# Attention maxima half a batch ahead of the scores, placed by quarters, with copies straight between SBUF tiles

### Which function is being tuned?

```python
x = x + 0.5 * ffn0(layernorm(x))      # 8 experts, the best 2 of each token, sigmoid gates
x = x + attn0(layernorm(x))           # the block of the change
x = x + 0.5 * ffn0(layernorm(x))
x = x + 0.5 * ffn1(layernorm(x))      # low rank, gelu
x = x + attn1(layernorm(x))           # one head, causal
x = x + 0.5 * ffn1(layernorm(x))

def attn0(x):                         # b, t, d = x.shape
    qkv = (x @ w_qkv).reshape(b, t, 3, 16, 8)
    q, k, v = [transpose(qkv[:, :, i], (0, 2, 1, 3)) for i in range(3)]
    q, k = apply_rope(q, cos, sin), apply_rope(k, cos, sin)
    scores = einsum('bhqd,bhkd->bhqk', q, k) / sqrt(8)
    out = einsum('bhqk,bhkd->bhqd', softmax(scores), v)
    return transpose(out, (0, 2, 1, 3)).reshape(b, t, d) @ w_out + b_out
```

### Which lines change?

The maxima of a batch are computed in the second half of the batch before it and in its own first half, and are turned, negated and placed in quarters of 8 pairs. Queries, keys and maxima are copied from the SBUF tiles where they are made straight into qx and kx; the copies of a whole batch start once the scores that read the same buffer are done. The negation and the copy of the values go from VectorE to ScalarE; the work at fixed steps gets other steps, and the combination, statistics, choice, positions and gates on VectorE are split into smaller groups.

```diff
-    M_B, V, XT, Q, QR, K, KR = 1, 3, 7, 11, 15, 19, 23
-    NORM = (27, 29, 32, 35)
-    M_A, BACK, PROJECT = 38, 41, 45
-    TAKE, COMBINE, STATISTICS, NORMALISE = 1, 41, 45, 53
-    ROUTE_STATISTICS, ROUTE_NORMALISE, ROUTE_XT, LOGITS, COUNT, EXPONENT = 50, 57, 59, 62, 25, 5
+    LAG = PAIRS // 2
+    QUARTER = PAIRS // 4
+    COUNT, NORM, BACK, PROJECT, V, ROUTE_XT, LOGITS = 1, (7, 10, 13, 16), 21, 24, 28, 38, 41
+    XT, Q, QR, K, KR = 45, 48, 51, 56, 59
+    TURN = (54, 4, 19, 35)
+    POSITIONS, GATES, CHOICE = (2, 4, 6), (9, 12, 15), (42, 44, 46, 47, 50, 53, 54)
+    ROUTE_STATISTICS, ROUTE_NORMALISE, EXPONENT = (27, 29), 33, 5
+    TAKE, COMBINE, STATISTICS, NORMALISE = 1, (18, 20, 22, 23), (30, 32), 36
...
-        row_max = sb("row_max", [P, 2, 2, HALF, NT])
-        neg_max = [sb(f"neg_max{k}", [32, P], F32R) for k in range(2)]
+        row_max = sb("row_max", [P, 4, 2, 2, NT])
+        neg_max = [sb(f"neg_max{q}", [16, P], F32R) for q in range(4)]
...
+        def maximum_in(t, n):
+
+            now, nxt = t.after(0), t.after(1)
+            if nxt and nxt.u == 0:
+                return (nxt, n) if n < LAG else None
+            if n < LAG:
+                return (now, n + LAG) if now else None
+            return (nxt, n - LAG) if nxt else None
+
+        ALONE, LAST = LAG, B * PAIRS - LAG
+
         def max_turn(at, n):
 
-            return n if at.u == 0 else PAIRS + 2 * PAIRS * (at.u - 1) + 2 * n
+            i = at.u * PAIRS + n
+            return i if i < ALONE else ALONE + 2 * (i - ALONE) + 1
 
         def score_turn(at, n):
-            return PAIRS + 2 * PAIRS * at.u + (n if at.u == B - 1 else 2 * n + 1)
+            i = at.u * PAIRS + n
+            return ALONE + (2 * i + 0 if i < LAST else LAST + i)
 
...
-                def place_max(at, half):
-                    sp.wait_ge(m_negated, at.u * 2 + half + 1)
-
-                    sp.dma_start(max_spilled[at.par, half].rearrange("a s i q -> (a s i) q"),
-                                 neg_max[half][:].bitcast(F32)).then_inc(max_spill_done[half], 16)
-                    sp.wait_ge(max_spill_done[half], 16 * (at.u + 1))
+                def place_max(at, q):
+                    sp.wait_ge(m_negated, at.u * 4 + q + 1)
                     for par in range(2):
                         row = 64 * par + MAX_ROW
-                        sp.dma_start(qx[at.par][row:row + 1, half * HALF:(half + 1) * HALF, :].bitcast(F32),
-                                     max_spilled[at.par, half, par].rearrange("s i q -> s (i q)").unsqueeze(0)
-                                     ).then_inc(m_placed[at.par][half], 16)
-
-                def spill(at):
-
-
-                    for n in range(2):
-                        sp.wait_ge(lo_done, at.u * 2 + n + 1)
-
-                        for half in range(2):
-                            sp.wait_ge(expanded[at.par][half], EXPANDS * at.pair)
-                        for part, source in enumerate((hi[n], lo[n], hi[n])[:2 + n]):
-                            sp.dma_start(spilled[at.par, n, :, part].rearrange("a d s t -> a (d s) t"),
-                                         source[:].bitcast(F32)).then_inc(spill_done[at.par], 16)
-
-                def expand(at, half):
-                    if isinstance(at.u, int) and at.u == 0:
-
+                        sp.dma_start(qx[at.par][row:row + 1, 2 * q:2 * q + 2, :].bitcast(F32),
+                                     neg_max[q][8 * par:8 * par + 8, :].bitcast(F32)).then_inc(m_placed[at.par][q], 16)
+
+                def expand(at):
+
+                    if at.u == 0:
                         sp.wait_ge(set_up, 1)
-                    if isinstance(at.u, int) and at.u == 1:
+                    if at.u == 1:
                         sp.wait_ge(q_filled, 2)
-                    slots = slice(half * HALF, (half + 1) * HALF)
-                    for n, wide in ((0, qx), (1, kx)):
-                        for par in range(2):
-                            for pair in range(2):
-                                to = 64 * par + 2 * DH * pair
-                                start = pair if n else 0
-                                sp.dma_start(wide[at.par][to:to + 2 * DH, slots, :].bitcast(F32),
-                                             spilled[at.par, n, par, start:start + 2, :, slots, :]
-                                             .rearrange("l d s t -> (l d) s t")).then_inc(expanded[at.par][half], 16)
-
                     sp.wait_ge(k_filled, 1)
                     for par in range(2):
                         row = 64 * par + MAX_ROW
-                        sp.dma_start(qx[at.par][row:row + 1, slots, :].bitcast(F32),
-                                     kx[0][MAX_ROW + 1:MAX_ROW + 2, 0:HALF, :].bitcast(F32)).then_inc(expanded[at.par][half], 16)
-
-                def iteration(t):
+                        sp.dma_start(qx[at.par][row:row + 1, :, :].bitcast(F32),
+                                     kx[0][MAX_ROW + 1:MAX_ROW + 2, :, :].bitcast(F32)).then_inc(expanded[at.par], 16)
+                    for n, wide in ((0, qx), (1, kx)):
+                        sp.wait_ge(lo_done, at.u * 2 + n + 1)
+                        parts = (hi[n], lo[n], lo[n], hi[n]) if n else (hi[n], lo[n], hi[n], lo[n])
+                        for par in range(2):
+                            for part, source in enumerate(parts):
+                                to = 64 * par + DH * part
+                                sp.dma_start(wide[at.par][to:to + DH, :, :].bitcast(F32),
+                                             source[64 * par:64 * par + 64, :].bitcast(F32)).then_inc(expanded[at.par], 16)
+
+                def iteration(t):
+                    if at := t.after(0):
+                        place_max(at, 1)
+                    if at := t.after(1):
+
+                        if prev := t.after(-1):
+                            sp.wait_ge(score_done, (prev.u + 1) * PAIRS)
+                        expand(at)
+                    if at := t.after(0):
+                        place_max(at, 2)
+                    if at := t.after(-1):
+                        sp.wait_ge(y_done[at.par], at.pair + 1)
+                        sp.dma_start(dst_v[at.u], y[at.par][:]).then_inc(y_stored[at.par], 16)
+                    if at := t.after(0):
+
+                        sp.wait_ge(y_done[at.par], at.pair)
+                        sp.wait_ge(kept[at.par], 16 * (at.pair + 1))
+                        sp.dma_start(res[at.par][:], src_v[at.u]).then_inc(res_loaded[at.par], 16)
                     if at := t.after(4):
                         norm.load(sp, at)
                         norm.fetch(sp, at)
                     if at := t.after(0):
-
-                        sp.wait_ge(y_done[at.par], at.pair)
-                        sp.wait_ge(kept[at.par], 16 * (at.pair + 1))
-                        sp.dma_start(res[at.par][:], src_v[at.u]).then_inc(res_loaded[at.par], 16)
-                        place_max(at, 1)
-                    if at := t.after(2):
-                        spill(at)
-                        sp.wait_ge(spill_done[at.par], SPILLS * (at.pair + 1))
-
-                        if now := t.after(0):
-                            sp.wait_ge(score_done, now.u * PAIRS + PAIRS // 2)
-                        expand(at, 0)
-                    if at := t.after(1):
-                        place_max(at, 0)
-                    if at := t.after(-1):
-                        sp.wait_ge(y_done[at.par], at.pair + 1)
-                        sp.dma_start(dst_v[at.u], y[at.par][:]).then_inc(y_stored[at.par], 16)
-                    if at := t.after(2):
-                        if now := t.after(0):
-                            sp.wait_ge(score_done, (now.u + 1) * PAIRS)
-                        expand(at, 1)
+                        place_max(at, 3)
                     if at := t.after(3):
                         sp.wait_ge(norm.combined[at.par], at.pair + 1)
                         sp.dma_start(src_v[at.u], norm.x[at.par][:]).then_inc(kept[at.par], 16)
+                    if at := t.after(1):
+                        place_max(at, 0)
 
...
-                        if nxt and k % 2:
-                            score_for_max(nxt, k // 2)
                         if now and k % 2:
                             score(now, k // 2)
+                        if (of := maximum_in(t, k // 2)) and k % 2:
+                            score_for_max(*of)
...
+                        if nxt and k == TURN[0]:
+
+                            if ahead:
+                                pe.wait_ge(sin_done, ahead.u * 2 + 1)
+                            else:
+                                pe.wait_ge(router.logit_copied, prev.u + 1)
+                            turn_max(nxt, 0)
...
+                        for q in range(4):
+                            at = now if q else nxt
+                            if at and k == TURN[q] + 1:
+                                act.wait_ge(m_turned, at.u * 4 + q + 1)
+
```

(219 more changed lines are left out.)

160 lines of the change are left out of this document (63 added, 97 removed).

### What does the profiler show before the change?

One profiled execution on the slowest core, in us unless ns is written; L12 is line 12 of the kernel. 1 busy time (PEld: TensorE's weight loads), 2 busy tenths in 40 slices (PEclk: granted clock), 3 DMA queues, 4 the chain that ended last, 5 costly groups with the idle time before them and its releaser, 6 DMA issues. The chain is left out here.

```text
span 1267.0 us, 19634 instructions
## 1 busy us (share of the span) xinstructions
PE 874.5 (69%) x5056; PEld 496.0 (39%) x5057; DVE 821.8 (65%) x2290; ACT 570.9 (45%) x1045; POOL 403.8 (32%) x457
## 2 busy tenths in 40 slices
PE   2230999520638898889797978784399927759967
PEld 1220888400212233333333333223288823336634
DVE  5554666460958788988788868624566638647654
ACT  0001555360006565656465646671355515525546
POOL 4675466410102020404040402022666621111123
PEclk9999999855759798989898989996599967879979
DMA  9412333123352516262625251000232223212034
GB/s 219 71 50 65 87 90 86 55 77 76 79 89 66 97 63 115 65 116 62 104 48 97 56 91 32 20 26 26 66 96 86 80 94 116 67 42 67 26 91 117
DMA packets 115670, 97.40 MB, mean 77 GB/s; under 512 B 19184, under 2 KB 103152, under 8 KB 113520
## 3 DMA queue, kind: packets, MB, share of 16 engines
q1 hardware_dynamic: 106896, 78.45, 27.4%
q0 software_dynamic: 8704, 18.11, 5.0%
HBM read 54.76 MB, written 41.48 MB: 76 GB/s over the span
## 5 line engine op out<-in xcount | busy, mean ns | idle before, releaser
L1140 DVE TENSOR_REDUCE heads_row_max<-heads_ring_ps 128x2 f32<-128x1024 f32 x256 | 307.2, 1220 | 106.8 <-PE heads_ring_ps L952 84.6
L1076 ACT ACTIVATE heads_prob<-heads_ring_ps 128x1024 f32<-128x1024 f32 x256 | 260.6, 1023 | 215.9 <-PE heads_ring_ps L933 213.8
L952 PE MATMUL heads_ring_ps<-heads_kx,heads_qx 64*128 64x512 f32 x512 | 130.3, 510 | 70.0 <-DMA heads_qx<-heads_kx 57.4
L933 PE MATMUL heads_ring_ps<-heads_qx,heads_kx 64*128 64x512 f32 x512 | 118.5, 467 | 59.5 <-DVE heads_row_max L1140 46.1
L921 PE MATMUL heads_value_ps<-heads_prob,heads_vx 128*32 128x512 f32 x1024 | 144.9, 640 | 9.5 <-ACT heads_prob L1076 9.3
L952 PEld LDWEIGHTS heads_ring_ps<-heads_kx,heads_qx 64*128 64x128 f32 x512 | 50.9, 197 | 202.5 <-issue 148.7
L1306 POOL DMA_INDIRECT moe_b_sorted_x<-route_xn,route_at_now x64 | 66.7, 1043 | 85.1 <-DVE route_at_now L1427 55.9
L933 PEld LDWEIGHTS heads_ring_ps<-heads_qx,heads_kx 64*128 64x128 f32 x512 | 49.8, 194 | 111.4 <-DVE heads_row_max L1140 82.9
L1700 POOL DMA_INDIRECT moe_a_sorted_y<-moe_a_expert_y,moe_a_expert_place x72 | 68.9, 957 | 49.0 <-issue 31.5
L1700 POOL DMA_INDIRECT moe_b_sorted_y<-moe_b_expert_y,moe_b_expert_place x72 | 69.0, 959 | 43.3 <-issue 31.2
L1306 POOL DMA_INDIRECT moe_a_sorted_x<-route_xn,route_at_now x64 | 65.8, 1028 | 36.0 <-issue 24.5
(11 more groups left out here) (309 smaller groups left out, 1899.4 us busy)
## 6 DMA issues: line engine op xcount, KB each, us to landing
heads_qx<-heads_spilled SPq DMA_DIRECT2D x64, 128.0 KB, 4.1
heads_kx<-heads_spilled SPq DMA_DIRECT2D x64, 128.0 KB, 6.0
heads_spilled<-heads_hi SPq DMA_DIRECT2D x24, 256.0 KB
moe_a_expert_x<-moe_a_sorted_x SPq DMA_DIRECT2D x72, 66.0 KB
moe_b_expert_x<-moe_b_sorted_x SPq DMA_DIRECT2D x72, 66.0 KB, 1.9
heads_result<-moe_a_sorted_y SPq DMA_DIRECT2D x8, 512.0 KB, 6.5
heads_spilled<-heads_lo SPq DMA_DIRECT2D x16, 256.0 KB
ffn_a_result<-moe_b_sorted_y SPq DMA_DIRECT2D x8, 512.0 KB, 4.3
```

Source lines behind the costliest of these rows:

```text
L933: last = nc.tensor.matmul(ring_ps[score_turn(at, n) % 3][:, low, :], rows(kx[at.par], head)[:, c * P:(c + 1) * P], rows(qx[at.par], head), ...
L952: last = nc.tensor.matmul(ring_ps[max_turn(at, n) % 3][:, low, :], rows(qx[at.par], head)[:, tile * P:(tile + 1) * P], rows(kx[at.par], he ...
L1076: nc.scalar.activation(prob[n % 4][:], ring_ps[score_turn(now, n) % 3][:], ACT.Exp, scale=float(DH) ** -0.5).then_inc(exp_done, 1)
L1140: nc.vector.tensor_reduce(row_max[:, half, :, slot % HALF, tile], ring_ps[max_turn(nxt, n) % 3][:], AX_X, ALU.max).then_inc(row_max_done, 1)
```

### How fast was the old version?

| what | value |
|---|---|
| time, median of 3 runs | 1278.72 us (1273.95 to 1279.62) |
| profiled execution: its own time | 1268.76 us |
| its span | 1267.0 us |
| TensorE busy over the span | 874.5 us (69%) |
| VectorE busy over the span | 821.8 us (65%) |
| ScalarE busy over the span | 570.9 us (45%) |
| 318 to 374 us, maxima of batch 0 alone: TensorE, VectorE busy | 27.31, 44.00 us of 56 |
| 374 to 437 us, first stretch with both | 52.73, 46.02 us of 63 |
| 562 to 624 us, a middle stretch with both | 52.13, 53.39 us of 62 |
| 750 to 812 us, last stretch with both | 48.73, 45.97 us of 62 |
| 812 to 860 us, scores of batch 7 alone | 37.20, 12.81 us of 48 |

### What was expected?

In a full stretch of 62 us neither VectorE (53.25 us busy, the floor) nor TensorE (54.82) is saturated; waits make up the rest. Gains of 23 (fill) + 17 (pipeline depth) + 15 (steady waits) = 55 us gave 1224 us, range 1192 to 1256.

### Faster or slower?

Change in run time: +4.6%.

The kernel after the change takes 1337.35 us (median of 4 runs, 1335.42 to 1355.47), against 1277.26 us for the kernel before in the same comparison: the ratio is 1.0463, 95% interval 1.043 to 1.0496. One of the four executions, the one of 1355.47 us, fell in a slower state of the chip, and the ratio leaves it out. The kernel is slower by 4.6%, where the forecast was 1224 us, 4.3% faster. The profiled execution has a span of 1336.7 us, 69.7 us more than before, at nearly the same busy time of TensorE (875.3 us against 874.5) and less of VectorE (806.5 us against 821.8). So the added time is idle time.

What follows compares the result with a forecast made beforehand.

Steps and rivals of the forecast that it cites:

- the rate of the direct copies: Copies between SBUF tiles in the fill: assumed to run at the loads' 130 GB/s, so the first maximum starts near 295 us.
- The fill: Before the first maximum: stores to DRAM go, and the first maximum starts near 295 us instead of 317.88, 23 us gained.
- The pipeline depth: Attention stage: 16 maxima and 16 scores move from running alone to running in pairs, about 17 us gained.
- The steady waits: TensorE's waits in full stretches: new leads remove most for queries and placed maxima; 15 us counted, VectorE's 53 us a floor.
- The 19 us: Waits for expanded queries: 57.4 us, of which 38.3 is the fill, so 19 us was taken as steady.
- the waits on the maximum reduction: Scores' waits, 46.1 us: to shrink only a little by moving negation and value copy to ScalarE and splitting routing work.
- The sum: Whole kernel: fill 23, pipeline depth 17 and steady waits 15 make 55 us gained, predicted 1224 us.
- the rival: Direct copies at 51 GB/s: 41 us a batch, some 14 us stall each, about 1325 us; slower by over 0.5%: 0.09.

### Why was the prediction wrong?

**The step that failed: the rate of the direct copies.** The prediction let the copies between SBUF tiles run at the 130 GB/s of the loads that they replace. Those loads wrote 16 adjacent partitions each; the new copies write 8. The copies move 65 GB/s in the fill (the time before the first maximum), over five microseconds in which nothing else runs, and 66 GB/s over 16 us of a steady batch. The 2 MB of a batch take 38.8 us there, from 440.08 us to 478.89 us, with 1.3 MB of other transfers issued from 456.81 us on. The main cause of the slower kernel is this rate: with the 8 rows of each copy put on every fourth partition, and nothing else changed (same bytes, same number of copies, same queue, same order), the kernel took 1209.58 us in place of 1337.35, and 1276.33 for the kernel before. Every second partition gave 1230.78 us. The copies' rates in the same five microseconds of the fill were 65, 108 and 163 GB/s, all at a DMA share of 0.50 to 0.53, so it was the spacing of the rows at the destination that held them and not the number of DMA engines at work.

The section "Door 1: The DMA port swizzle" of the Trainium skill's page "SBUF — State Buffer" says that groups of 4 adjacent partitions share a port of about 27.2 GB/s; by it 8 adjacent rows reach 2 ports (an estimate from the page: 54 GB/s), rows over 16 partitions 4 (109 GB/s), rows over 32 partitions 8 (218 GB/s). The trace agrees on the middle one (108 GB/s) and on the order. The 65 GB/s on adjacent rows are a fifth more than the first estimate, and no run shows why. The 163 lie below the third; there the copies were issued one each 0.60 to 0.85 us, 2.10 MB in 12.0 us, so that the issues alone allow 175 GB/s (an estimate from the timeline). That ports are the reason for the effect of the spacing is the page's account; the runs show the effect.

**Why a slow copy cost so much.** In the new schedule the buffer for a batch's queries and keys comes free at the start of the batch before it, and they are wanted half a batch later, some 30 us. 38.8 us of copies that start some 8 us into the batch (440.08 us, where its scores start at 432.27) don't fit: the third quarter is wanted at 460.3 us and there at 478.9. The scores meet the delay first, because the third quarter of maxima is placed behind the copies: 110.0 us of waits in seven batches, 15.7 us each, and after such a wait TensorE ran at a granted clock of 0.50 (a pair of matmuls took 0.79 us in place of 0.50). A batch took 75.3 us in place of 62.6. From the first maximum to the last score the profiled execution needed 609.2 us in place of 540.4; these 68.8 us are all but one of the 69.7 that the whole kernel lost. Where the wait is entered is not where it comes from: with the placements issued into ScalarE's queue, and the copies held back to the same moment as before, the kernel stayed at 1335.16 us and the wait stood under the copies of keys instead (108.1 us with the fill).

**The start of the copies.** With the placements in ScalarE's queue and no such hold, the kernel took 1295.83 us, 39 us less than with it; the two profiled executions, 1295.04 and 1324.56 us, lie 29.5 us apart. Without the hold the copies start 11.5 us sooner in the first batch and some 5 us in a later one, and TensorE waits 39.3 us for rows of qx and kx after the fill, where it waits 83.3 us with the hold. So a wait ahead of the copies in SyncE's program, for a negation that has nothing to do with them, cost 4 to 6 us a batch, about what it held them back. The prediction did not look at that order. The queue of the placements by itself, with the start of the copies the same, was worth 2 us (1335.16 us against 1337.35), which is within the scatter.

**The fill, forecast as 23 us gained: nothing.** The stores to DRAM went, but the first maximum starts at 319.48 us, where it was 317.88: 35.7 us stand in their place, of slow copies and, from 294.68 us on, 0.8 MB of loads among them. With rows on every fourth partition it starts at 299.49 us, 18 us sooner; the mechanism was right, and its size rested on the rate.

**The pipeline depth, forecast as 17 us gained: there.** The parts with maxima alone and with scores alone took 56.3 and 46.3 us, and take 33.9 and 25.7 us: 43 us less, for half a stretch more with both, 31 us. That is 12 us gained (13 with fast copies), a little less than forecast. It exists in the slower kernel too, and is buried under the waits.

**The steady waits, forecast as 15 us gained: mis-sized in its parts.** The 19 us that the prediction took from the waits for queries loaded from DRAM as steady were not: only 7.5 us of them fell behind 374 us, and one wait of 11.6 us into the part with maxima alone. But the waits on the maximum reduction, which were to shrink only a little, fell from 58.7 us to 11.9 us with fast copies, and waits on ScalarE's exponentials of 31.2 us took part of their place. The batch then takes 59.8 us (six batches between 343.03 and 701.67 us), 2.8 us less than before, about 20 us in seven.

**The sum and the rival.** With fast copies the total gain is 66.8 us by the medians, where 55 was forecast. The three terms as measured, 18, 13 and 20 us, forecast as 23, 17 and 15, make 51 us, and the two profiled executions (1268.76 and 1216.99 us) lie 51.8 us apart. So with fast copies the sum comes out about right, in part because its errors cancel. The way to slower that the prediction named, copies at 51 GB/s with a stall of 14 us a batch and 1325 us in all, is what happened, with 12.7 us a batch and 1337 us. Slower at all was given a chance of 0.09, for want of a look at why some transfers ran at 51 GB/s. The price was close partly by luck: the 51 GB/s came from the stores to DRAM, and those were slow for another reason: they used the DMA engines to a share of 0.13, two of sixteen, where the copies used half of them. The section "Why a DMA increments its semaphore by 16 and not by 1" of the Trainium skill's page "DMA: Bandwidth & Descriptors" says that the number of engines is the largest up to 16 that divides the slowest dimension of both sides; by it the stores, with an outer dimension of 2, get 2 engines and the copies, with 8 rows, get 8. The trace agrees with both: shares of 0.13 and 0.50.

### What carries over to other kernels?

Before a transfer is rerouted, count the partitions that each of its pieces writes and their spacing: here the same copies moved 65 GB/s into adjacent partitions and 163 GB/s with the rows spread out, and where the rows are a contraction dimension their order is free. Compare a transfer's time with the time between its buffer coming free and its first use, from the moment when the issuing queue really gets to it, with every unrelated wait ahead of it in program order. When one transfer is entered as the cause of a long wait, look at what stands before it in the same queue.

### What did the runs show of the hardware that was not expected?

- Copies between SBUF tiles, of 8 rows of 16 KB at the destination, ran at 65, 108 and 163 GB/s for rows on adjacent, every second and every fourth partition, at one and the same DMA share of about 0.5.
- Two placements of 4 KB in a queue of their own, issued together at 421.28 us while the copies of another queue were under way, took 14 us to land. In another run such a pair, issued at 447.67 us, was there at 461.3, 12 us before the last of the copies that had been issued ahead of it. So the other queue carried them past part of the copies, but not past the delay.
- Eight placements a batch issued by ScalarE in place of SyncE went with 19 us more when the copies were fast (1228.16 us against 1209.58), and with 44.9 us of standstill of ScalarE behind its own issues, against 4.1.
